# Joined graph attention and routing: scales for two graphs at once, rows normalised by ScalarE, routing one period later with five row buffers

**Profile.** The page is one execution under the profiler, slowest core; times in us unless marked ns, Lnnn a source line. Parts: engine busy times, 40 slices in busy tenths (PEclk is TensorE's granted clock), DMA queues, the critical chain, the costliest instruction groups (busy, mean ns, idle before and its releaser), DMA issues. The chain is left out here.

```text
span 5239.1 us, 86513 instructions
## 1 busy us (share of the span) xinstructions
PE 3943.1 (75%) x25676; PEld 2550.0 (49%) x25676; DVE 2917.1 (56%) x11064; ACT 2032.1 (39%) x5102; POOL 1730.9 (33%) x1979
## 2 busy tenths in 40 slices
PE   3999978888888539999986867389574777741995
PEld 1333337777777313333364556357464444431663
DVE  5666654444444766666578867512477455542444
ACT  1666643333333005666632255234265344420331
POOL 3445410000000015455263136744523222136445
PEclk9999985555555659999998878689788899965997
DMA  4333339000000013333100022144431000001445
GB/s 127 112 104 110 104 147 409 1 0 0 0 0 0 0 54 117 103 98 117 39 5 1 0 74 79 41 134 142 137 104 33 1 0 0 0 24 52 128 127 162
DMA packets 237304, 377.89 MB, mean 72 GB/s; under 512 B 24832, under 2 KB 157056, under 8 KB 228672
## 3 DMA queue, kind: packets, MB, share of 16 engines
q1 hardware_dynamic: 218688, 337.44, 20.2%
q0 software_dynamic: 18432, 38.31, 2.1%
HBM read 210.70 MB, written 164.95 MB: 72 GB/s over the span
## 5 line engine op out<-in xcount | busy, mean ns | idle before, releaser
L1344 DVE CUSTOM_DVE_ANT_0 mha_seen<-mha_score,mha_mask 128x512 f32<-128x512 f32 x1024 | 686.9, 689 | 458.3 <-PE mha_score L1115 455.2
L1247 ACT ACTIVATE mha_prob<-mha_turned 128x512 f32<-128x512 f32 x1024 | 609.0, 601 | 491.6 <-PE mha_turned L1126 461.6
L1115 PE MATMUL mha_score<-mha_k_rows,mha_q_rows 96*128 96x512 bf16 x1024 | 397.7, 391 | 58.2 <-DMA mha_k_rows<-split_rows 29.6
L3345 POOL DMA_INDIRECT expert_rows<-expert_y,expert_target x320 | 307.8, 962 | 372.3 <-DVE expert_y L3491 154.4
L1125 PE MATMUL mha_turned<-mha_maskT,core_ident_bf 128*128 128x512 bf16 x1024 | 393.0, 384 | 4.2 <-ACT mha_prob L1247 3.5
L1126 PE MATMUL mha_turned<-mha_q_rows,mha_k_rows 99*128 99x512 bf16 x1024 | 391.2, 382 | 0.0
L1499 PE MATMUL lstm_gates<-lstm_h_part,lstm_w_part 128*128 128x16 f16 x4608 | 270.4, 179 | 124.6 <-DVE lstm_h_part L1661 124.5
L1449 POOL TENSOR_TENSOR core_mid<-lstm_hist,lstm_per_unit 128x256 f32 x32 | 23.5, 735 | 942.7 <-DVE lstm_hist L1662 942.7
L1499 PEld LDWEIGHTS lstm_gates<-lstm_h_part,lstm_w_part 128*128 128x128 f16 x4608 | 230.3, 108 | 212.4 <-DVE lstm_h_part L1661 165.3
L1492 PE MATMUL lstm_gates<-lstm_xg,core_ident 128*128 128x48 f32 x1024 | 327.9, 420 | 0.7 <-ACT lstm_xg L1567 0.7
L1653 DVE SCALAR_TENSOR_TENSOR lstm_prod<-lstm_act 128x32 f32<-128x32 f32 x512 | 98.5, 192 | 364.1 <-ACT lstm_act L1573 364.1
(11 more groups left out here) (553 smaller groups left out, 9266.5 us busy)
## 6 DMA issues: line engine op xcount, KB each, us to landing
routed_rows<-lstm_blank SPq DMA_DIRECT2D x66, 1056.0 KB, 26.9
core_params<-adj SPq DMA_DIRECT2D x32, 1024.0 KB, 6.0
gat_adj_raw<-adj SPq DMA_DIRECT2D x32, 1024.0 KB, 5.5
mha_q_rows<-split_rows SPq DMA_DIRECT2D x64, 384.0 KB, 4.5
mha_k_rows<-split_rows SPq DMA_DIRECT2D x64, 384.0 KB, 5.3
expert_x<-routed_rows SPq DMA_DIRECT2D x80, 264.0 KB
expert_w<-weights SPq DMA_DIRECT2D x80, 256.0 KB
combine_pair<-expert_rows SPq DMA_DIRECT2D x32, 512.0 KB, 4.7
```

The lines of the kernel that those rows point to most:

```text
L1115: pe.matmul(score[n % 2][:, :], rows[0][s][0:ROWS, h, t * P:(t + 1) * P], rows[1][s][0:ROWS, h, :], start=True, stop=True).then_inc(S["sco ...
L1247: act.activation(prob[:, n % RING, :], turned[n % 2][:, :], ACT.Exp, scale=-1.0).then_inc(S["prob_ready"], 1)
L1344: dve.tensor_tensor_reduce(seen[n % 2][:, :], score[n % 2][:, :], mask[1 - s][:, t, :], 1.0, 3e38, ALU.add, ALU.min, low[g][:, t, j:j + 1] ...
L3345: pool.indirect_dma_start(out=core.y_rows[NUMBER][:, :], out_offset=bass.IndirectOffsetOnAxis(ap=target[q][:, t:t + 1], axis=0), in_=y_buf ...
```

**Old kernel.**

| what | value |
|---|---|
| time, median of 3 runs | 5235.74 us (5234.17 to 5244.65) |
| profiled execution | 5240.87 us |
| its span in the profile | 5239.1 us |
| granted TensorE clock, mean of the span | 0.811 |
| window 3100 to 3170 us, busy PE / DVE / ACT / POOL | 52.02 / 51.58 / 43.69 / 25.24 us |
| window 3240 to 3310 us, busy PE / DVE / ACT / POOL | 49.20 / 49.79 / 37.43 / 44.66 us |
| window 3345 to 3380 us, busy PE / DVE / ACT / POOL | 2.23 / 25.21 / 0.26 / 26.77 us |
| indirect transfers of the router | 128, median 962 ns on GpSimd, 3173.9 to 3412.8 us |

**Task.**

```python
# x: (512, 128) of one graph, adj: (512, 512) of 0/1, W: (128, 128), a: (256,)
xn = layernorm(x)                       # statistics of the layer before
h = xn @ W
s, t = h @ a[:128], h @ a[128:]         # one number per node each
z = leaky_relu(s[:, None] + t[None, :] + mask(adj), 0.2)
x = x + softmax(z, axis=-1) @ h         # graph attention with the residual
r = renorm(x)                           # layernorm, and its result normalised once more
logits = r_inner @ Wr + br              # (512, 8), the router
gate, expert = two largest of softmax(logits), divided by their sum
# every row r goes to the two regions of rows that belong to its experts,
# with four more columns: its mark, its line and its two gates
```

**Patch.** ScalarE normalises the rows of the attention, with four activations per graph that take scale and bias, where GpSimd had two operations. GpSimd makes the router's scales for two graphs in one chain, in every second period. Every step of the routing is one period later; there are five row buffers instead of four, and eight periods of routing after the last graph instead of seven. In the other graph attention, which has no router, GpSimd normalises as before. The Router also gets a second form (`renorm=False`) that is not used here.

```diff
+RING = 5
-        self.sent = [[m.sem(f"sent{i}{s}") for s in range(4)] for i in range(2)]
+        self.sent = [[m.sem(f"sent{i}{s}") for s in range(RING)] for i in range(2)]
...
-        self.arg, self.term, self.half = (m.sb(f"r_{n}", [P, T]) for n in ("arg", "term", "half"))
-        self.rows = [m.sb(f"r_rows{s}", [P, R, ROW]) for s in range(self.RING)]
+        self.arg, self.term, self.half = (m.sb(f"r_{n}", [P, 2, T]) for n in ("arg", "term", "half"))
+        self.rows = [m.sb(f"r_rows{s}", [P, R, ROW]) for s in range(RING)]
...
-    def scales(self, pool, b):
+    def scales(self, pool, g):
...
-        mean, var = self.core.x_stat[:, b, :, 0], self.core.x_stat[:, b, :, 1]
+        two = slice(2 * g, 2 * g + 2)
+        mean, var = self.core.x_stat[:, two, :, 0], self.core.x_stat[:, two, :, 1]
...
# gat_stage
-        LAST = B + 6 if route else B - 1
+        LAST = B + 7 if route else B - 1
...
-            need(pool, "stat_done", STATS[False])
-            normalise(0)
-            normalise(1)
             if route:
                 router.constants(pool)
-            for b in range(LAST + 1):
-                if b + 2 < B:
-                    normalise(b + 2)
-                if route and 0 <= b - 1 < B:
-                    need(pool, "stat_out", b)
-                    router.scales(pool, b - 1)
-                if route and b >= 7:
-                    half = (b + 1) % 2 * T
-                    router.scatter(pool, (b - 7) // 2, range(half, half + T))
+                for b in range(2, LAST + 1):
+                    if b % 2 == 0 and b // 2 - 1 < B // 2:
+                        need(pool, "stat_out", b)
+                        router.scales(pool, b // 2 - 1)
+                    if b >= 8:
+                        half = b % 2 * T
+                        router.scatter(pool, b // 2 - 4, range(half, half + T))
+                return
+            need(pool, "stat_done", STATS[False])
+            for b in range(B):
+                normalise(b)
...
# TensorE
-                if route and 0 <= b - 3 < B:
-                    route_rate(b - 3)
-                if route and 6 <= b and b % 2 == 0 and b // 2 - 3 < B // 2:
-                    route_count(b // 2 - 3)
+                if route and 0 <= b - 4 < B:
+                    route_rate(b - 4)
+                if route and 7 <= b < B + 7 and b % 2:
+                    route_count((b - 7) // 2)
...
-                if route and 0 <= b - 2 < B:
-                    route_turn(b - 2)
+                if route and 0 <= b - 3 < B:
+                    route_turn(b - 3)
...
# ScalarE
+            def normalise(b):
+                s = b % 2
+                need(act, "xt_done", b - 1)
+                need(act, "stat_done", STATS[False])
+                for t in range(T):
+                    ins = act.activation(xn[s][:, t, :], core.x_res[:, b, t, :], ACT.Identity, scale=rstd[:, b, t:t + 1],
+                                         bias=shift[:, b, t:t + 1])
+                ins.then_inc(S["xn_ready"], 1)
+
+            if route:
+                normalise(0)
+                normalise(1)
             rows_in(0)
             project(0)
...
             project(1)
+            if route:
+                normalise(2)
             for b in range(LAST + 1):
...
-                if route and 5 <= b < B + 5 and b % 2:
-                    router.exponents(act, (b - 5) // 2)
+                if route and 6 <= b < B + 6 and b % 2 == 0:
+                    router.exponents(act, b // 2 - 3)
...
-                if route and 0 <= b - 2 < B:
-                    router.take_turned(act, b - 2, row_ps)
+                if route and 0 <= b - 3 < B:
+                    router.take_turned(act, b - 3, row_ps)
...
                     project(b + 2)
-                if route and 0 <= b - 1 < B:
-                    router.normal(act, b - 1)
+                if route and b + 3 < B:
+                    normalise(b + 3)
+                if route and 0 <= b - 2 < B:
+                    router.normal(act, b - 2)
...
# VectorE
+                if route and 7 <= b < B + 7 and b % 2:
+                    router.mark_rows(dve, (b - 7) // 2, t_ps)
                 if route and 6 <= b < B + 6 and b % 2 == 0:
-                    router.mark_rows(dve, b // 2 - 3, t_ps)
-                if route and 5 <= b < B + 5 and b % 2:
-                    router.pick(dve, (b - 5) // 2)
-                if route and 0 <= b - 3 < B:
-                    router.take(dve, b - 3, rate_ps[(b - 3) % 2])
-                    if b % 2 == 0:
-                        router.lower_logits(dve, b // 2 - 2)
+                    router.pick(dve, b // 2 - 3)
+                if route and 0 <= b - 4 < B:
+                    router.take(dve, b - 4, rate_ps[b % 2])
+                    if b % 2:
+                        router.lower_logits(dve, (b - 5) // 2)
```

More of the change, by code:

```diff
@@ L2120, with __init__ @@
              "r_counted", "r_chain", "r_marked", "r_table"]
-    SCALE_STEPS = 10
     CONSTANTS = 10
     R = 2 * T
-    RING = 4
-    def __init__(self, m, core, k, S):
-        self.core, self.k, self.S = core, k, S
+    def __init__(self, m, core, k, S, renorm):
+        self.core, self.k, self.S, self.renorm = core, k, S, renorm
         R = self.R
-        self.sent, self.dram = core.sent[0], core.rows[0]
+        number = int(not renorm)
+        self.sent, self.dram = core.sent[number], core.rows[number]
+        self.source = core.x_res if renorm else core.mid
         self.scale, self.inner, self.back, self.shift = (m.sb(f"r_{n}", [P, B, T]) for n in ("scale", "inner", "back", "shift"))
-        self.arg, self.term, self.half = (m.sb(f"r_{n}", [P, T]) for n in ("arg", "term", "half"))
-        self.rows = [m.sb(f"r_rows{s}", [P, R, ROW]) for s in range(self.RING)]
+        self.arg, self.term, self.half = (m.sb(f"r_{n}", [P, 2, T]) for n in ("arg", "term", "half"))
+        self.rows = [m.sb(f"r_rows{s}", [P, R, ROW]) for s in range(RING)]
         self.xT = m.sb("r_xT", [P, N])
@@ L2158, in constants @@
                                                      **{"base": 0, "channel_multiplier": 0, **how}).then_inc(S["r_const"], 1)
-        pool.memset(self.half[:, :], -0.5).then_inc(S["r_const"], 1)
+        pool.memset(self.half[:, :, :], -0.5).then_inc(S["r_const"], 1)
         pool.memset(self.order[:, :, :], 1.0).then_inc(S["r_zero"], 1)
@@ L2174, in constants @@
         iota(self.order_e[:, :], [[1, E_]])
-    def scales(self, pool, b):
+    def scales(self, pool, g):
         S = self.S
-        if b:
-            pool.wait_ge(S["r_scaled"], b)
+        if g:
+            pool.wait_ge(S["r_scaled"], g)
         else:
             pool.wait_ge(S["r_const"], self.CONSTANTS)
-        chain = Chain(pool, S["r_scale"], self.SCALE_STEPS * b)
-        mean, var = self.core.x_stat[:, b, :, 0], self.core.x_stat[:, b, :, 1]
[L2185 to L2204, removed]
@@ new lines, in scales @@
+        steps = 10 if self.renorm else 4
+        chain = Chain(pool, S["r_scale"], steps * g)
+        two = slice(2 * g, 2 * g + 2)
+        mean, var = self.core.x_stat[:, two, :, 0], self.core.x_stat[:, two, :, 1]
+        arg, term, half = self.arg[:, :, :], self.term[:, :, :], self.half[:, :, :]
+        scale, inner, back, shift = (t[:, two, :] for t in (self.scale, self.inner, self.back, self.shift))
+        if self.renorm:
+            chain.step(pool.tensor_scalar(arg, var, LN_EPS, None, ALU.add))
+            chain.step(pool.tensor_scalar(shift, mean, -1.0, None, ALU.mult))
+            chain.settle()
+            chain.step(pool.tensor_tensor(scale, arg, half, ALU.pow))
+            chain.settle()
+            chain.step(pool.tensor_tensor(term, scale, scale, ALU.mult))
+            chain.step(pool.tensor_tensor(shift, shift, scale, ALU.mult))
+            chain.settle()
+            chain.step(pool.tensor_tensor(term, term, var, ALU.mult))
+            chain.settle()
+            chain.step(pool.tensor_scalar(arg, term, LN_EPS, None, ALU.add))
+            chain.settle()
+            chain.step(pool.tensor_tensor(inner, arg, half, ALU.pow))
+            chain.settle()
+            chain.step(pool.tensor_tensor(back, arg, inner, ALU.mult))
+            chain.step(pool.tensor_tensor(scale, scale, inner, ALU.mult))
+            pool.tensor_tensor(shift, shift, inner, ALU.mult).then_inc(S["r_scaled"], 1)
+        else:
+            chain.step(pool.tensor_tensor(term, mean, mean, ALU.mult))
+            chain.settle()
+            chain.step(pool.tensor_tensor(term, term, var, ALU.add))
+            chain.settle()
+            chain.step(pool.tensor_scalar(arg, term, 1e-6, None, ALU.add))
+            chain.settle()
+            chain.step(pool.tensor_tensor(term, arg, half, ALU.pow))
+            chain.settle()
+            pool.tensor_copy(scale, term).then_inc(S["r_scaled"], 1)
@@ L2206, in scatter @@
+        assert chain.n == steps, chain.n
     def scatter(self, pool, g, rows):
-        s = g % self.RING
```

(56 more changed lines are left out.)

**Predicted.** The prediction took the hand-over between ScalarE and TensorE, each waiting for the other every period, to bound the router's graph attention. ScalarE's 15 us, the start's 2 and the tail's 6 summed to 23 us slower, 5257 us, range 5240 to 5272.

**Effect.** Change in run time: +1.1%.

The kernel with the change took 5290.65 us (median of 7 runs, 5278.9 to 5302.44); the kernel before took 5233.74 us beside it (8 runs). The ratio is 1.0110, with a 95% interval of 1.0091 to 1.0129: 57 us slower. The direction was forecast; 5257 us and the upper end of the range, 5272 us, were not enough.

A forecast was written before the change was run, and what follows sets the result against it.

The forecast's parts named there:

- The change makes the kernel slower: Whole kernel: predicted 5257 us, 23 us slower; chance of slower 0.74, within 0.2% 0.16, faster 0.10.
- ScalarE's normalise lies on the path: Graph attention with the router: four activations, 1.66 us per period ahead of the exponentials, 21.6 us at most, counted as 15.
- What is taken from GpSimd is off the path: Graph attention with the router: fewer GpSimd operations and half the scale chains save nothing while graphs are in flight.
- The tail grows by 6 us: GpSimd's scatters after the last statistics: 64 behind the last scales instead of 56, 86.5 us against 80.2.
- The fifth buffer frees nothing: Row buffers of the attention: the added one frees nothing that anyone waited for.
- the start costs 2 us: Start of the attention: two graphs are normalised ahead of the first copy, adding 2 us.
- The strongest rival: Scattering periods: GpSimd's 17 to 18 us of work is the limit; seven shrink by 3 us each, about 5222 us; faster 0.10.
- The sum: Whole kernel: 15 us for ScalarE, 2 for the start and 6 for the tail make 23 us slower, 5257 us.

**Why the kernel became slower, and where the forecast was right and wrong.**

The main cause of the 57 us is that ScalarE, and no longer GpSimd, normalises the rows of the attention. With that one part taken back, and everything else of the change kept, the kernel took 5258.47 us beside 5253.8 us of the kernel before, a ratio of 1.0009 (0.9999 to 1.0019), against 1.0110 (1.0091 to 1.0129) with it. Some 52 us of the 57 hang on it.

It costs in two ways, one that was forecast too small and one that the forecast put at nothing. The first: four more activations stand on ScalarE just ahead of the exponentials that TensorE waits for. The second: GpSimd's two operations had also parted its scatters. With them gone, and the scales made for two graphs at once, nothing stood between the two halves of a pair, sixteen scatters went out in a row, and signals of TensorE came only when the run had drained, up to 10.7 us after the computed end of the matmuls.

- **The change makes the kernel slower.** Right: ratio 1.0110.
- **ScalarE's normalise lies on the path and costs at most 13 x 1.66 us = 21.6 us, counted as 15.** Right in kind, too small in size, and the bound did not hold. The four activations take 1.65 us in the kernel after, as forecast. Moved alone into the kernel before, they made each period 2.0 us longer in the trace, and the kernel 23 us slower (1.0045, 1.0028 to 1.0061). That interval, 15 to 32 us, does not exclude 21.6 us; the trace does, with 12.2 us over six periods without scatters, where 1.66 each give 10. ScalarE's later waits swallowed nothing. Of the 2.0 us, 1.5 us are seen directly in the two timelines: the exponential started 2.03 or 2.19 us after the copy of the projected rows before, and 3.57 or 3.72 us after it in the kernel after. The remaining half microsecond was not traced.
- **What is taken from GpSimd is off the path, so taking it away changes nothing while graphs are in flight.** The first half is right: the normalised rows were ready about 16 us early. The conclusion was the step that failed: it put at nothing what cost time. Work off the path can still keep other work apart. With the scatters alone put sixteen in a row in the kernel before, it became 23 us slower (1.0052, 1.0035 to 1.0069), of which about 7 us are eight more scatters in its tail (98.2 us against 91.3 in the traces); with most runs parted again by a wait in the kernel after, the ratio fell from 1.0110 to 1.0079 (1.0057 to 1.0101), the excess from 57 to 44 us, and periods of 29 to 30 us to 23 to 25 us. The forecast had no term for this at all. In the traces of the kernel after with ScalarE's and with GpSimd's normalise, graphs 8 to 13 differ by 25.2 us; six times the 2.3 us by which the earlier periods differ are 13.8, so by this estimate about 11 us are the second effect.
- **The tail grows by 6 us, since eight more scatters follow the last scales.** Right in mechanism. From the last statistics to the last scatter it grew by 7.7 us: the scales of two graphs took 6.3 us where 4.6 were counted. From the last division to the expert stage it grew by 10.9 us, and by 10.8 us when only the scatters were put one period later; that kernel was 5 us slower (1.0011, 1.0001 to 1.0022).
- **The fifth buffer frees nothing, and the start costs 2 us.** The head of the stage grew by 0.6 us; the buffer was not tried by itself.
- **The strongest rival was that GpSimd's 17 to 18 us of work per period limit the kernel, and that relieving it gives 5222 us.** It does not: from 3205 to 3345 us, where GpSimd scatters, its busy time fell from 101.56 to 56.73 us of 140, and graphs 8 to 13 took 149.9 us instead of 118.9.
- **The sum.** 15 + 2 + 6 = 23 us over the 5235.74 us that the kernel before then had gives 5259 us, not 5257. The slip of 2 us changes nothing in the outcome.

The terms do not add up as parts by themselves. ScalarE's normalise alone cost 23 us and runs of sixteen alone 23 us, the longer tail within the latter: 46 of the 57. But with GpSimd's normalise put back, 5 us are left, although the later routing, the scales for two graphs and only 3.2 us between the runs of eight are all still there, and ScalarE still waited up to 8.1 us for turned rows of the router. In that kernel's trace graphs 1 to 7 took 106.3 us, 8.0 us less than before, so later routing and fewer scales also gave something back there; which of the two was not tried. That the cost of a run of scatters depends on which hand-over of TensorE it meets would fit all this, and is not shown.

Left open: what holds TensorE's signals back. The adjacency loads do not: without them the stage lasted 443.0 us against 443.1. Whether it is the making of the descriptors, the 128 rows of each scatter or their signals was not tried. The clock is no explanation for the longer periods without scatters: with ScalarE's normalise alone the granted clock was 0.85 in 3100 to 3190 us, as before, and the periods still grew by 2.0 us. In 3205 to 3345 us it was 0.73 in the kernel after and 0.78 before, and no run parts what this adds to the long periods from what follows from them. Sums over the stage compare executions on different chips: for ScalarE's normalise alone and for runs of sixteen alone they are about 34 us above the kernel before, where launches on one chip differ by 23, so they are good to some 10 us.

**What to carry to other kernels.**

Before work is moved off an engine because its idle time is free, look at what its instructions keep apart: here two operations between two runs of scatters, useless on the path, spared the pipeline, by the estimate above, about 11 us over three pairs of graphs. Where two engines hand work back and forth, count an addition ahead of a hand-over in full and per period, even when both engines have idle time. And when a wait ends together with an unrelated queue, and not with the instruction that should end it, vary that queue alone.

**What the runs showed of the hardware.**

While GpSimd's indirect scatters run, signals of TensorE's matmuls arrive late: 1 to 3 us after the computed end for runs of eight in most places, up to 10.7 us in runs of sixteen in the kernel after and 13.2 us with runs of sixteen in the kernel before. In one such run three signals came within 0.16 us, though 1.14 us of matmuls lay between the first two. By the Trainium skill, page "SBUF — State Buffer", section "SBUF: two separate sides", engine ports and DMA ports cannot contend and TensorE waits for nobody in reading SBUF. No run here shows where in the chip the signals were held, so it may lie elsewhere; but no engine can be taken as undisturbed by scatters on that ground, as the measured waits of up to 14.2 us show.

GpSimd's power on 128x8 took 1.67 to 2.08 us, on 128x4 mostly 1.04 us, while most of the nine other operations of the chain took 0.2 us at either size: one chain for two graphs saves more on the small operations than on the powers.
